# The neighbour network's last layer in 15 wide products per tile, and longer TensorE pieces in the mixing stage

### Which function is being tuned?

```python
topk_val, topk_idx = jax.lax.top_k(logits, 15)        # 15 neighbours per token
G = jnp.einsum('bhtkd,bhtjd->bhtkj', P_sel_norm, P_sel_norm)   # their pairwise products
rel = jnp.concatenate([G, feat_a[..., None], delta[..., None]], axis=-1)   # 17 features
h = gelu(rel @ W1 + b1)                               # neighbour network, 64 wide
h = gelu(h @ W2 + b2)
z = jnp.tanh(h @ Wc + bc)                             # last layer: 2 coordinates ...
mix = (h @ Wm + bm)[..., 0]                           # ... and one weight per neighbour
w = softmax(mix)
# bilinear samples of a 16 x 16 palette at z, summed with w, then @ Wo
```

### Which lines change?

The last layer makes one product per neighbour: both halves of the hidden values (the two tiles `H2`, which lie side by side in `PT`) are the 64 stationary columns, and all 6 columns of the weights move. The results of the two sub-tokens then lie side by side in the same 64 partitions, so VectorE adds the bias in two instructions of 64 partitions and moves the second half to partitions 64 to 127. The token order within the pairwise products and the loads of `lb` follows (`q % 2` and `q // 2` change places). TensorE's pieces get fewer: pairwise products 4 for 8, last layer 1 for 4, palette products 4 for 8, output 2 for 4; `ORDER` loses 208 letters `m` of TensorE's 512 and `FILL` the entries beside them.

```diff
-                    if k and k % 4 == 0:
+                    if k and k % 8 == 0:
                         yield
                     for q in range(4):
-                        at = 64 * (q // 2) + 2 * k + q % 2
+                        at = 64 * (q % 2) + 2 * k + q // 2
...
-            hv = [p_.H2[p].rearrange("p (c k) -> p c k", k=16) for p in range(2)]
+            hv = PT[:, 1024:2048].rearrange("p (c k) -> p c k", k=16)
             for k in range(15):
-                if k % 4 == 0:
+                if k == 0:
                     yield
                     w.wait_ge(*m_.A.at("k1", c))
-                for p in range(2):
-                    for q in range(2):
-                        rows = slice(64 * p + 32 * q, 64 * p + 32 * q + 32)
-                        x = e.matmul(pb[rows, 3 * k:3 * k + 3], hv[p][:, :, k], wcm[:, 3 * q:3 * q + 3], start=True, stop=True)
+                x = e.matmul(pb[0:64, 6 * k:6 * k + 6], hv[:, :, k], wcm[:, :], start=True, stop=True)
             x.then_inc(*m_.P("z"))
             for k in range(16):
-                if k % 2 == 0:
+                if k % 4 == 0:
                     yield
...
             for k in range(8):
-                if k % 2 == 0:
+                if k % 4 == 0:
                     yield
...
-            b3 = pb[:, 0:45].rearrange("p (k j) -> p k j", j=3)
+            bq = pb[0:64, 0:90].rearrange("p (k q j) -> p k q j", q=2, j=3)
+            bc3 = bcm[:, :].unsqueeze(1).to_broadcast([128, 15, 3])
             yield
             w.wait_ge(*m_.P.at("z", c))
             w.wait_ge(*m_.A.at("ex", c - 1))
+            e.tensor_tensor(z3[0:64], bq[:, :, 0, :], bc3[0:64], ALU.add).then_inc(*m_.V("za"))
             if i:
-                e.tensor_tensor(z3, b3, bcm[:, :].unsqueeze(1).to_broadcast([128, 15, 3]), ALU.add).then_inc(*m_.V("z"))
+                e.tensor_tensor(z3[64:128], bq[:, :, 1, :], bc3[64:128], ALU.add).then_inc(*m_.V("z"))
...
-                at = 128 * i + 64 * (q // 2)
+                at = 128 * i + 64 * (q % 2)
                 e.dma_start(p_.lb[32 * q + 16:32 * q + 17, :].rearrange("a (c k) -> a c k", k=16),
-                            dscr[at:at + 64, :].rearrange("(c u) k -> u c k", u=2)[q % 2:q % 2 + 1]).then_inc(*p_.rel("rel"))
+                            dscr[at:at + 64, :].rearrange("(c u) k -> u c k", u=2)[q // 2:q // 2 + 1]).then_inc(*p_.rel("rel"))
```

More of the change, by code:

```diff
@@ L111 @@
         "sfffsggffssgzzgssfssgsfsssszsgsssfzsssszssgssszssgsfsszsgoszoosossssfzfgssozossosasasasgsssaassasasasasgsssp"
[L112 to L130, removed]
@@ L131 @@
-        "ldelmmmmcccccbbbccccbbebeeedbebbededlldedllllllelldddcdccccccccedeededdedeeeddeddeeeeeeeee",
+        "pfsssspssopsgssososgsoosssssssoopssssasaasfsssaasaaapsaspfmsgssmpssmpsmsgspomfmsspoosmosmsossmmsgsmmsosomssp"
+        "fsasfasassspsasaassaasasmpmgsssgsmmpspmssmosssoosoosfsmsmmsmspgmosomsmpsaasagsmsmgmsmmsaasamsafsaapfssbsbsbs"
+        "mmpsmpbpbbpsmbsbsbmsmslolsgsossoooslsllfmssllmmgslmsmlslopmspossccccmscamcsgccsamcsapmpssfsmsdmdadsdsmdasafg"
+        "sdsaadadpsdssgsbsmbbossgsmfoopmmbpbboobbbsmmsslslsgmssmmsollsolsmlpllsmgpmaplslmaapsgmccccssccmsmcscsmcmfssm"
@@ new lines @@
+        "eseeeaseseedassedsaesddfdgaaamsddsmdpmdbsbomsbsmpsmpsoooobmbbsmbsbfsbmmslspolossppgslmlllsallamasmsmlslgmmms"
+        "mfcccasmscasaccsccssacafsaeseeespmeesmdesbedepdmsdssmbbdpgsopdmsmdddbbobsobsbbooslgfslsmsssllollsloslmsmmpms"
+        "lglspaspasmcascsmccgpmccsmmcsmcscmasaemeesadeseedfesddadasaesfemdsdsmmbmpsddgbbsmsompsfpbsoosbobsobbsbmmsgsm"
+        "msspmlsolsmosppsslllmlallsafmgagslmmsmlmfmcspsacccccssaascasaasccgmsmseeesemdmseemsmesdsbdsdbdsebeofspdpdddo"
+        "obsopbobsgbbbmmsslmsmlmsmsmsmslpslollospppllagamsamspmmlmlfsgcsfcsacascccscsccasasaaseeeesmeedsesedmsesmdsdb"
@@ new lines @@
+        "bmsdspbpggddosmddmbosobsbobomsbsbmmsmssmsplmlosmsmposllspsalslllapsaflssplmmmccmcccgmscgcscscaaaseeedesmmeem"
+        "sasaeamsedseddsbdbpbspdsdsmmddbosbfgboosomosbsbbsfsmmmlslpsmomsmosppsllllsallsmsgaaspfsllmsmggmmcscccsmcpcas"
+        "cascascaasaeseeseesemsmdeesdsedsdmspmbdbbpsmdfodmddsbbbososbboobfmsgslslsmsmomoslslsmlplsllspspmlflpsgcacsmc"
+        "mspcccmmcgsccmsamsaesemeseegdesesedsadsedgsdasammmmdfdsdadsaasmsmosbbbsoooospbsbbfpbsmsbbsmmosmsmlslsmmspoms"
+        "fgslslslllplmsgmlsmlmspacsmacccscsscascsscspcpgsgemeemememddddmseemmeadsaaseaasgaodsdsddbssbmbssoosoombspbpb"
@@ L132 @@
+        "smbbsmmsbmpsmopolpslsmssmslallalllsmmalmslscsppcccccsccceeeedsmmseemmeaedsaseadddsaasmamddbsddsbbommmpmoobpb"
+        "obobbbmmmlpmlmspmplllllolopplmalmaamcccccccccaaeedadeddemedemmaaeeadsemddbdbbpmmmpmbmbmbpbbbpmmpbplbblmmpmml"
+        "lllbllbmbmbbblmlllcccccclllllcclcleleedededdemdemememmmcmmcdmdddcbmbbcmmmcmcbbcbmbbbcmcmlmdlmededdedelllllle"
+        "emmmmeddedldelmmcccccbbbccccbbebeeedbebbededlldedllllllelldddcdccccccccedeededdedeeeddeddeeeeeeeee",
     "DVE":
@@ L201 @@
     "091909062040000000025030020020010000010010000100100000010000500001020020000070000901000001020000000000000020"
[L202 to L220, removed]
@@ L221 @@
-    "000000001200023000700160100000000001020000000000920005000000920930000200004200000920000920")
+    "200002000200000000000000000010010001000000100500002000000000000000200000000000000000000000004000000000010000"
+    "000100000000001100300000000001000000010000000200000000000000000000000000520000003000000030000000000000200002"
+    "000000100000000000000010100000000000000000000000000001000000000002000000003000000000000000000002020000000000"
+    "200000000000300020000000000100000000000000000130000000000000000000000000000000000000000000010030010100000000"
@@ new lines @@
+    "001003000060001000000000000000000000000000000000000000000000000000000000200000000000000000000000001000000000"
+    "000200000000000322000000003010300000100300200000000000000000000000000000000000000000000000220000000000000000"
+    "000000000000000000000000010000000000010000000000003000000000000000000000000000000000004030000000000000000000"
+    "001000000000000000000000000000000040000000000000000005000000000000000012000000000300000001000000000000000001"
+    "000000000000000004000000000000000000000000000000000000020000000000000000000000002000052000000006030000000000"
@@ new lines @@
+    "200000000000000000000000000000000000000000000000000000000000000000000400000000200000000000330090006000000000"
+    "000000000000000000000000050000000000000000000000000000000000000000000000000000000000000030000000400000000000"
+    "200200030002130000800000000000000000000000000000000000000000000000000000000000100000000000000000200000001000"
+    "000000104000000000000100000000030100030000000500000000000000000001000000000000000000000000000000000000000000"
+    "000000000000000000000000100000000000000041000000060000000000500000000100000010000000000000200000000000000200"
@@ L226, in program @@
+    "040000000000000000000000000000000000000000050000000008209300000000000201000000000000000000000000040001000000"
+    "000000000200000000000000000040000000020000930047200100000000000000000000000000000000000020000000000000000000"
+    "000000000000000062540000100010000901000010200000000001000000000000000000000001000000000000200003000000000000"
+    "00000000000000001200023000700160100000000001020000000000920005000000920930000200004200000920000920")
 def program(nc, t):
@@ L432, in _program @@
     m_.X = ev("mix_X", ["x"])
-    m_.V, m_.V0 = ev("mix_V", ["cl", "z", "mx", "xy", "rc", "nw", "wt"]), ev("mix_V0", ["z"])
+    m_.V, m_.V0 = ev("mix_V", ["cl", "za", "z", "mx", "xy", "rc", "nw", "wt"]), ev("mix_V0", ["z"])
     m_.G = ev("mix_G", ["ux", "uy", "u4"])
@@ L1226, in mix @@
             w.wait_ge(*m_.A.at("ex", c - 1))
+            e.tensor_tensor(z3[0:64], bq[:, :, 0, :], bc3[0:64], ALU.add).then_inc(*m_.V("za"))
             if i:
-                e.tensor_tensor(z3, b3, bcm[:, :].unsqueeze(1).to_broadcast([128, 15, 3]), ALU.add).then_inc(*m_.V("z"))
+                e.tensor_tensor(z3[64:128], bq[:, :, 1, :], bc3[64:128], ALU.add).then_inc(*m_.V("z"))
             else:
-                e.tensor_tensor(z3, b3, bcm[:, :].unsqueeze(1).to_broadcast([128, 15, 3]), ALU.add).then_inc(*m_.V0("z"))
+                e.tensor_tensor(z3[64:128], bq[:, :, 1, :], bc3[64:128], ALU.add).then_inc(*m_.V0("z"))
                 w.wait_ge(*PV.at("ns", 0))
+                w.wait_ge(*m_.V.at("za", c))
                 w.wait_ge(*m_.V0.at("z", c // NT))
```

### What did one profiled run look like?

The page is one execution under the profiler, slowest core; times in us unless marked ns, Lnnn a source line. Parts: engine busy times, 40 slices in busy tenths (PEclk is TensorE's granted clock), DMA queues, the critical chain, the costliest instruction groups (busy, mean ns, idle before and its releaser), DMA issues.

```text
span 1443.9 us, 47049 instructions
## 1 busy us (share of the span) xinstructions
PE 1272.2 (88%) x18497; PEld 827.3 (57%) x18497; DVE 1000.0 (69%) x4442; ACT 821.1 (57%) x2193; POOL 910.0 (63%) x1321
## 2 busy tenths in 40 slices
PE   7877878898989998998989898998999989898996
PEld 3333545555556665666556565755656565666664
DVE  4878786778867778787677877677887755464442
ACT  3232352556666565667565655657574737557764
POOL 5345666677957676686775676576856546655531
PEclk8786576989989999899989998699999979999999
DMA  6000000000010000000010000000000010001000
GB/s 170 2 1 13 26 19 18 26 14 27 10 29 10 22 16 17 17 17 21 7 31 6 15 21 13 21 7 22 14 12 28 9 31 9 27 21 30 4 3 7
DMA packets 27256, 29.35 MB, mean 20 GB/s; under 512 B 12142, under 2 KB 22287, under 8 KB 27026
## 3 DMA queue, kind: packets, MB, share of 16 engines
q0 software_dynamic: 8336, 16.73, 4.2%
q1 hardware_dynamic: 18690, 9.51, 2.4%
HBM read 24.91 MB, written 2.29 MB: 19 GB/s over the span
## 4 chain that ended last, share of the span: by engine, by line
PE 48%; POOL 21%; issue 13%; DVE 10%; ACT 7%; DMA 1%; another core or an unknown queue 0%; POOLq 0%; SPq 0%; DVEq 0%; ACTq 0%
PE ps L708 5%; POOL sb L1883 4%; PE ps L542 3%; PE ps L764 3%; PE ps L596 2%; DVE ps L1041 2%; PE ps L610 2%; PE ps L621 2%; POOL sb L1924 2%; PE ps L640 2%; PE ps L643 2%; POOL sb L1743 2%; PE ps L788 2%; DVE ps L1033 1%; PE ps L797 1%
## 5 line engine op out<-in xcount | busy, mean ns | idle before, releaser
L1883 POOL DMA_INDIRECT sb<-table,sb x240 | 241.9, 1008 | 82.1 <-issue 50.6
L1041 DVE TENSOR_TENSOR_SCAN ps<-ps,sb 128x47 f32<-128x47 f32 (+3 forms) x1024 | 271.0, 265 | 29.8 <-ACT sb L1455 1.5
L1033 DVE TENSOR_TENSOR ps<-sb,ps 128x24 f32<-128x24 f32 (+3 forms) x1024 | 193.2, 189 | 14.7
L542 PE MATMUL ps<-sb 128*128 128x512 bf16 x585 | 184.4, 427 | 8.3 <-ACT sb L1668 3.2
L1743 POOL TENSOR_TENSOR sb<-sb 128x1 f32<-128x1 f32 x128 | 72.9, 571 | 148.0 <-DVE sb L976 146.5
L610 PEld LDWEIGHTS ps<-sb 32*32 32x32 f32 x2032 | 41.7, 109 | 111.1 <-DVE sb L1013 66.8
L610 PE MATMUL ps<-sb 32*32 32x32 f32 x2032 | 70.7, 211 | 38.9 <-DVE sb L1013 36.5
L621 PEld LDWEIGHTS ps<-sb 32*32 32x32 f32 x2032 | 42.0, 110 | 97.7 <-DVE sb L1049 52.6
L982 DVE TENSOR_TENSOR sb<-ps,sb 128x128 f32<-128x128 f32 x112 | 32.1, 288 | 92.5 <-PE ps L708 31.8
L1379 ACT ACTIVATE sb<-ps 128x128 f32<-128x128 f32 x128 | 35.1, 276 | 102.7 <-PE ps L565 102.2
L1049 DVE TENSOR_TENSOR sb<-ps,sb 128x32 f32<-128x32 f32 x254 | 45.9, 181 | 67.0 <-PE ps L610 64.7
(11 more groups left out here) (316 smaller groups left out, 3561.3 us busy)
## 6 DMA issues: line engine op xcount, KB each, us to landing
sb<-table,sb POOLq DMA_INDIRECT x240
sb<-in_cs SPq DMA_DIRECT2D x16, 128.0 KB
table<-sb SPq DMA_DIRECT2D x17, 64.0 KB, 1.5
sb<-dscr SPq DMA_DIRECT2D x64, 2.0 KB
out<-sb SPq DMA_DIRECT2D x16, 64.0 KB, 1.7
sb<-in_x SPq DMA_DIRECT2D x3, 256.0 KB, 5.4
sb<-in_wex SPq DMA_DIRECT2D x1, 512.0 KB, 4.3
sb<-in_rvx SPq DMA_DIRECT2D x1, 512.0 KB, 4.4
```

Of the source, the lines that this page charges most:

```text
L542: e.matmul(b[:, 0:512], onesb[:, :], onesb[:, :].unsqueeze(1).to_broadcast([128, 4, 128]), start=True, stop=True)
L1033: e.tensor_tensor(at(psP, p + ROW - 3 - 2 * m, [ROW, 3], [2, m], [1, 2]), AC[:, row(n, k), :, HIST - 2 * m:HIST].rearrange("p r (a b) -> p ...
L1041: e.tensor_tensor_scan(at(psD, 16 + k + COMB * skip, [COMB, 3 * ROW - skip]), at(psP, p + skip, [1, 3 * ROW - skip]), Q[:, i % 32, skip:3 ...
L1883: e.indirect_dma_start(GA[:, k, :], None, table[0:128 * i + 128, :] if i else table0, bass.IndirectOffsetOnAxis(u[:, k:k + 1], 0)).then_in ...
```

### What were the times without the change?

| what | value |
| --- | --- |
| median of 3 runs | 1441.91 us (1435.53 to 1443.06) |
| profiled execution | 1445.71 us, span 1443.9 us |
| TensorE matmul busy | 1272.2 us, 88%, 18497 records |
| TensorE weight load busy | 827.3 us, 57% |
| VectorE busy | 1000.0 us, 69% |
| ScalarE busy | 821.1 us, 57% |
| GpSimd busy | 910.0 us, 63% |
| granted TensorE clock, mean | 0.899 of full speed |

### Faster or slower?

Slower: a run takes 1.6% more time than it did.

The kernel became slower: 1463.66 us, median of 10 runs (1460.22 to 1469.77), beside 1442.14 us before; ratio 1.0156, 95% interval [1.013, 1.0181], or 22 us. The profiled executions are single ones and lie closer together, 1456.34 and 1445.71 us; their granted clocks are 0.903 after and 0.899 before, so a lower clock isn't the reason for these 10.6 us. Over the executions after, the granted clock was 0.889 to 0.907, mostly lower in the slower ones; of those before only the profiled one has its clock on record here, so what part of the 22 us goes with the clock isn't shown.

The account below looks back on a forecast made before the run. TensorE was taken to bound the kernel through most of the span. Of 14 us from the layer and 12 us of issue, 61% or 16 us count, minus 4 us: net 12 us less, 1430 us, range 1416 to 1445.

Parts of the forecast that it names:

- The pace: Last layer's products on TensorE: 45 ns a record, 1.35 us a tile, 0.9 us less, 14 us over 16 tiles.
- The prediction's other side: Last layer's loads don't overlap, near 161 ns; 4.8 us a tile, scan waits; say 1460 us; slower by over 0.5%: 0.12.
- The saved waits for issue: Last layer's weight loads idle 16.8 us on issue alone; a quarter of the instructions should save some 12 us.
- The share of the path: TensorE and issue make about 61% of the chain that ended last, so 16 of 26 us saved count.
- The longer pieces: Mixing stage's longer pieces delay the scan's small matmuls; 4 us for this and VectorE's extra bias instruction per tile.
- The wait that the prediction named, the scan's: The scan's small matmuls stand longer behind the mixing stage's longer pieces; within the 4 us taken for both costs.

### Why was the prediction wrong?

The main cause of the 22 us is the pace of the 15 products, made worse by the longer pieces that they stand among. All 15 load their 64 columns into one and the same column group (PSUM partitions 0 to 63); the loads follow each other, a record takes 115 ns, and a tile's layer holds TensorE for 3.46 us without a break, where at the first tile it took 2.23 us in up to four pieces. With each product cut in two over two column groups, and everything else of the change left, the layer fell from 55.4 to 32.2 us and the kernel's ratio to before from 1.0156 to 1.0003 [0.9971, 1.0034]. With the piece lengths of before put back instead, and the 15 products left, the ratio was 1.0074 [1.0041, 1.0107].

- **The pace was mis-sized.** The prediction took 45 ns a record for the 64-column products, because half the weights load and only 6 columns move, and so 0.9 us less per tile. Measured were 115 ns and 1.2 us more at the first tile, 14.0 us more over all 16. The load and not the movement sets the pace: weight loads cover 54.0 of the layer's 55.4 us. The prediction's other side was this mechanism, "64-column loads into one group don't overlap", at 161 ns and 1455 to 1467 us; any slower kernel had been given a chance of 0.12. That its range holds the measured 1463.66 us is partly luck: by its own sum the measured 3.46 us a tile would have cost only some 3 us after the 16.8 us of saved issue that it counted, and it has no term for the other longer pieces. The Trainium skill, page "TensorEngine Tiling (Array Packing)", section "Key Properties", says that different tiles can load weights and multiply in parallel; the trace agrees, with 33.5 ns a record in two groups and 115 ns in one.
- **The saved waits for issue were counted too high.** The prediction took 16.8 us of idle time before the layer's weight loads and expected 12 us of it back. That figure adds the waits before two kinds of records, 10.6 us before weight loads and 6.3 us before matmuls; after the change 1.8 us and nothing were left. So time in which no matmul ran could fall by 6.3 us at most. And the palette products' waits for issue rose from 5.9 to 9.6 us.
- **The share of the path wasn't borne out.** The prediction let 61% of what TensorE saves reach the end, the share of TensorE and issue in the chain that ended last. Where the products ran in two groups with the piece lengths of before, the layer took 5.5 us less of TensorE and its matmuls waited 5.6 us less for issue; by that share this is a gain of 6.8 us. Measured was 1.0013 [0.9974, 1.0052], between 3.8 us faster and 7.5 us slower, with the second bias addition in it. With the longer pieces put alone into the kernel before, TensorE had 13.6 us less work and 27 us more time without work, and the kernel was slower. Added work did count: the 15 products with the old pieces had 17.7 us more TensorE work in the layer and took 10.7 us longer.
- **The longer pieces were priced too low.** The prediction took 4 us for them together with the second bias addition. Put alone into the kernel before, they cost 1.28% [0.73, 1.83], 18.5 us: 6.2 us with the layer in one piece alone, 9.4 us with the other three kinds alone. The wait that the prediction named, the scan's, is the smaller part: in the trace of the longer pieces alone the scan's last product started 6.2 us later (at 1190.3 us), of 13.7 us between the profiled spans.
- **How the parts add up stays open.** Products alone 10.7 us and pieces alone 18.5 us make 29 us, where both cost 22 us; the intervals are too wide to tell this from a plain sum. But with the two-group products the same longer pieces cost nothing that was measured, although TensorE's time without work rose by 29.6 us there; its work had fallen by 24.5 us. That a longer piece costs only where the layer itself runs long isn't shown: the other three kinds cost 9.4 us with the layer still in four pieces.

Two more things weren't separated. The executions with the products alone and with the longer pieces alone had mean granted clocks of 0.900 and 0.902, the kernel before on the same chip 0.907 and the two-group kernel with the longer pieces 0.906; whether the lower clock is part of the cause or follows from the waiting isn't shown. And the second bias addition and the swapped token order weren't tried alone; both are in the two-group kernels, which are as fast as the kernel before within 0.5%, so they hold no large part of the 22 us, unless the shorter layer there hides it.

### What carries over to other kernels?

In this kernel fewer TensorE instructions were no gain, because each had to wait for the load of the one before: count what a product loads, and into which column group, before counting products. With the longer pieces, fifteen products a tile in one group cost 55.4 us where thirty in two groups cost 32.2 us and sixty in four 37.1 us. With a fixed order of pieces, time taken off TensorE turned into its waiting time (13.6 us less work, 27 us more waiting) while time added was paid in part, so a share of the chain was no price for a gain.

### What was not expected of the hardware?

The layer's 3.46 us per tile don't depend on the granted clock. At tile 5, where the clock had fallen to 0.50 (1.2 GHz) behind an idle time of TensorE of 2.9 us, it took 3.47 us; at tile 6, at 1.00 (2.4 GHz), 3.46 us (the layer's busy time of TensorE, then of weight loads, with records, the clock, and DMA, in the stretches of these two tiles' layers):

```profile
583.48:586.95 3.47, 3.47 (x30) 3.38 (x30) 0.50 0.06 19
652.63:656.09 3.46, 3.46 (x30) 3.37 (x30) 1.00 0.02 5
```

A load of 64 columns that lie 64 bytes apart took 54.0 us / 480 = 112.5 ns. The Trainium skill, page "TensorE: Matmul & The Clock Gate", section "LDWEIGHTS (loading the stationary operand)", gives columns divided by 1.2 in ns, which makes an estimate of 53 ns for 64 columns; the trace has twice that, and the measurement decides. Being fp32 alone doesn't account for it: the loads of line 704, of 128 adjacent fp32 columns, start 112 ns apart in the same trace where the clock is 1.00 (median), and 213 ns apart where it is 0.50. So the 64 columns took as long as 128 adjacent ones at the higher clock, and unlike them no longer at the lower. Whether this comes from the distance of the columns or from the narrow group wasn't tried.
